# A quantised feed-forward stage: fp32 tiles transposed with the rounding constant in them, normalisation moved to GpSimd, and the stage written out without its loop

**Profile.** The page is one execution under the profiler, slowest core; times in us unless marked ns, Lnnn a source line. Parts: engine busy times, 40 slices in busy tenths (PEclk is TensorE's granted clock), DMA queues, the critical chain, the costliest instruction groups (busy, mean ns, idle before and its releaser), DMA issues. The chain is left out here.

```text
span 1027.5 us, 25098 instructions
## 1 busy us (share of the span) xinstructions
PE 930.1 (91%) x7074; PEld 762.7 (74%) x7074; DVE 768.7 (75%) x2574; ACT 748.8 (73%) x2136; POOL 524.5 (51%) x992
## 2 busy tenths in 40 slices
PE   4999999999999999999999699997999966677775
PEld 3888888888888888888888555546999965344443
DVE  3788888888888888888888645536666684989984
ACT  4788878888888888888888565554555524799996
POOL 3544444445444544444443422364444492788885
PEclk9999999999999999999999889998999988999999
DMA  8100000000000000012000000001111000000001
GB/s 215 38 2 22 21 20 0 20 20 20 0 20 20 20 0 20 20 54 89 0 1 2 22 1 0 1 1 31 32 31 31 21 1 1 11 31 20 31 31 42
DMA packets 26539, 24.78 MB, mean 24 GB/s; under 512 B 5248, under 2 KB 25856, under 8 KB 26496
## 3 DMA queue, kind: packets, MB, share of 16 engines
q1 hardware_dynamic: 26208, 24.26, 8.0%
q10 hardware_dynamic: 288, 0.00, 0.0%
HBM read 20.06 MB, written 4.19 MB: 24 GB/s over the span
## 5 line engine op out<-in xcount | busy, mean ns | idle before, releaser
L375 POOL TENSOR_SCALAR probs<-probs,rowinv 128x128 f32<-128x128 f32 x256 | 96.0, 375 | 290.0 <-DVE rowinv L553 290.0
L678 PE MATMUL bank<-kH,q_st 128*128 128x256 f32 x512 | 148.9, 312 | 3.5 <-DVE q_st L534 2.4
L440 ACT ACTIVATE q_st<-bank 64x256 fp32r<-64x256 f32 x256 | 96.5, 377 | 56.9 <-PE bank L664 53.4
L679 PE MATMUL bank<-kL,q_st 128*128 128x256 f32 x512 | 133.8, 283 | 0.0
L449 ACT ACTIVATE probs<-probs,negmax 128x256 f32<-128x256 f32 x256 | 127.8, 499 | 0.0
L688 PE MATMUL bank<-ident,probs 128*128 128x128 f32 x768 | 126.0, 273 | 1.0 <-DVE probsT L557 0.7
L534 DVE SCALAR_TENSOR_TENSOR q_st<-bank,q_st 64x256 fp32r<-64x256 f32 x256 | 108.1, 422 | 25.1 <-ACT q_st L440 15.6
L376 POOL TENSOR_SCALAR probs<-probs,rowinv 128x256 f32<-128x256 f32 x256 | 123.4, 482 | 0.0
L701 PE MATMUL bank<-probsT,v_sb 128*64 128x256 f32 (+1 forms) x1024 | 111.5, 338 | 1.5 <-DVE oL L512 1.5
L547 DVE CUSTOM_DVE_ANT_0 probs<-bank,mask 128x256 f32<-128x256 f32 x256 | 107.5, 420 | 0.0
L678 PEld LDWEIGHTS bank<-kH,q_st 128*128 128x128 f32 x512 | 97.8, 191 | 5.8 <-DVE q_st L534 3.4
(11 more groups left out here) (234 smaller groups left out, 2768.9 us busy)
## 6 DMA issues: line engine op xcount, KB each, us to landing
x_all<-in_x_dram SPq DMA_DIRECT2D x16, 256.0 KB, 2.8
ctx_sb<-in_ctx_dram SPq DMA_DIRECT2D x16, 256.0 KB, 3.0
ctx<-in_ctx_dram SPq DMA_DIRECT2D x16, 256.0 KB, 2.7
out_dram<-x_all SPq DMA_DIRECT2D x16, 256.0 KB, 2.2
raw<-in_L_xattn_W_q_dram SPq DMA_DIRECT2D x1, 1024.0 KB, 8.2
raw<-in_L_xattn_W_o_dram SPq DMA_DIRECT2D x1, 1024.0 KB, 11.3
raw<-in_L_ffn_w_gate_dram SPq DMA_DIRECT2D x1, 1024.0 KB, 7.5
raw<-in_L_ffn_w_up_dram SPq DMA_DIRECT2D x1, 1024.0 KB, 10.2
```

The source lines that it names most:

```text
L440: act.activation(q_st[rows, p % 2, h, :], q_bank[rows, 0:SEQ], ACT.Copy, scale=DK ** -0.5).then_inc(q_high, 1)
L678: pe.matmul(ps, qt, kH[:, par, :], start=True, stop=False)
L679: i = pe.matmul(ps, qt, kL[:, par, :], start=False, stop=True)
```

**Starting point.**

- time, median of 3 runs: 1030.05 us (1029.66 to 1030.25)
- span of the profiled execution: 1027.5 us (its own time was not taken apart from the runs above)
- instructions in the span: 25098
- TensorE matmul busy: 930.1 us (91%)
- VectorE busy: 768.7 us (75%)
- ScalarE busy: 748.8 us (73%)
- GpSimd busy: 524.5 us (51%)
- mean granted TensorE clock: 0.979

**Computes.**

```python
def _act_quant(x):
    scale = 127.0 / jnp.clip(jnp.max(jnp.abs(x), axis=-1, keepdims=True), 1e-05)
    xq = jnp.clip(jnp.round(x * scale), -128.0, 127.0) / scale
    return x + jax.lax.stop_gradient(xq - x)
def _bitlinear(x, w):
    return jnp.einsum('bsi,oi->bso', _act_quant(x), _weight_quant(w))
def _L1_ffn_ref(x, w_gate, w_up, w_down):          # w_gate, w_up (1024, 256), w_down (256, 1024)
    gate = jax.nn.silu(_bitlinear(x, w_gate))
    up = _bitlinear(x, w_up)
    return _bitlinear(gate * up, w_down)
...
x = x + jnp.tanh(g_xattn[0]) * _L0_xattn_ref(_layernorm(x), ctx_1024, ctx_1024, ...)
x = x + jnp.tanh(g_ffn[0]) * _L0_ffn_ref(_layernorm(x), ...)
x = x + jnp.tanh(g_xattn[1]) * _L1_xattn_ref(_layernorm(x), ctx_1024, ...)
x = x + jnp.tanh(g_ffn[1]) * _L1_ffn_ref(_layernorm(x), w_gate, w_up, w_down)
```

**Modification.** The hidden tile (`zh`) and the input tile (`zxn`) are no longer rounded down to bf16 on GpSimd (`zhq`, `zxq` and both operations go). TensorE transposes the fp32 tiles that still hold the constant, and the constant is taken off where the transposed tile leaves PSUM: on ScalarE for the hidden tile, on VectorE for the input tile. The transposed hidden tile now fills two banks (5 and 6), its copy in SBUF has two buffers, and the down product has one bank (7) where it had two. The layer normalisation moves from ScalarE (scale and bias, with `znm` from GpSimd) to GpSimd (subtract and multiply). In a step of TensorE the two transposes stand ahead of the up product, and the down product is last; the order on GpSimd and ScalarE changes as the diff shows. `loop4` becomes straight-line code. A hunk that only renames semaphores is left out.

```diff
--- before.py
+++ after.py
@@ -59,7 +59,8 @@
         def sem(name):
             return whole.enter_context(nc.semaphore(name))
-        bank = [whole.enter_context(nc.psum_tensor(f"bank{i}", [P, 512], F32)) for i in range(8)]
+        banks = whole.enter_context(nc.psum_tensor("banks", [P, 8, 512], F32))
+        bank = [banks[:, i, :] for i in range(8)]
         x_all = sb("x_all", [P, NT, D])
         ident = sb("ident", [P, P])
         ident16 = sb("ident16", [P, P], BF16)
...
@@ -1165,33 +1166,25 @@
         zmv = sb("zmv", [P, 2], F32, p4)
         zve, zamax, zdq, zsc, zhmax, zhdq, zhsc = (sb(n, [P, 1], F32, p4) for n in (
             "zve", "zamax", "zdq", "zsc", "zhmax", "zhdq", "zhsc"))
-        zrs, znm = sb("zrs", [P, 2], F32, p4), sb("znm", [P, 2], F32, p4)
+        zrs = sb("zrs", [P, 1], F32, p4)
         zdeq = sb("zdeq", [P, 2, 2], F32, p4)
         zrd = sb("zrd", [P, 4], F32, p4)
         zxn = sb("zxn", [P, 2, D], F32, p4)
-        zxq = sb("zxq", [P, D], BF16, p4)
         zxT = sb("zxT", [P, KD, P], BF16, p4)
         zg, zh = sb("zg", [P, FF], F32, p4), sb("zh", [P, 2, FF], F32, p4)
         zd = sb("zd", [P, 2, D], F32, p4)
-        zhq = sb("zhq", [P, 2, FF], BF16, p4)
-        zhT = sb("zhT", [P, KF, P], BF16, p4)
+        zhT = sb("zhT", [P, 2, KF, P], BF16, p4)
         QMAX = 127.0
         stored = [sem("stored0"), sem("stored1")]
-        xq_bank, hT_bank, d_bank = bank[0], bank[5], bank[6:8]
+        xq_bank, hT_banks, d_bank = bank[0], banks[:, 5:7, :], bank[7]
         HALF = KF * P
         turned = (WgT, WuT, WdT)
         def loop4(eng, step):
-
-            for k in range(-4, 2):
+            for k in range(-4, NT + 2):
                 step(0, k)
-            with eng.Fori(0, (NT - 8) // 4) as it:
-                for k in range(2, 6):
-                    step(it * 4, k)
-            for k in range(2, 10):
-                step(NT - 8, k)
         with nc.Block() as block:
             @block.gpsimd
@@ -1204,35 +1197,31 @@
                         pool.sem_inc(pool_goes, 1)
                         pool.tensor_scalar(zve[:, :], zmv[:, 1:2], LN_EPS, 1.0, ALU.add, ALU.mult).then_inc(z_eps, 1)
                         pool.wait_ge(z_eps, nth(n))
-                        pool.tensor_tensor(zrs[:, par:par + 1], zve[:, :], half[:, 0:1], ALU.pow).then_inc(z_rstd, 1)
-                        pool.wait_ge(z_rstd, nth(n))
-                        pool.sem_inc(pool_goes, 1)
-                        pool.tensor_scalar(znm[:, par:par + 1], zmv[:, 0:1], zrs[:, par:par + 1], -1.0, ALU.mult, ALU.mult).then_inc(z_nm, 1)
+                        pool.tensor_tensor(zrs[:, :], zve[:, :], half[:, 0:1], ALU.pow).then_inc(z_rstd, 1)
                     if inside(i0, k, NT):
-                        pool.wait_ge(z_ha, nth(i + 1))
-                        pool.wait_ge(z_hT, nth(i - 1))
-                        pool.sem_inc(pool_goes, 1)
-                        pool.tensor_scalar(zhq[:, k % 2, :], zh[:, k % 2, :], -ROUND, 1.0, ALU.add, ALU.mult).then_inc(z_hb, 1)
-
+                        pool.wait_ge(z_hmax, nth(i + 1))
                         pool.wait_ge(z_res, nth(i - 3))
                         pool.sem_inc(pool_goes, 1)
                         pool.tensor_scalar(zrd[:, k % 4:k % 4 + 1], zhdq[:, :], dmean[:, 0:1], 1.0, ALU.mult, ALU.mult).then_inc(z_rd, 1)
+                    if inside(i0, k + 3, NT):
+                        n, par = i + 4, (k + 3) % 2
+                        pool.wait_ge(z_dq, nth(n))
+                        pool.sem_inc(pool_goes, 1)
+                        pool.tensor_scalar(zxn[:, par, :], zxn[:, par, :], zsc[:, 0:1], ROUND, ALU.mult, ALU.add).then_inc(z_xq, 1)
+                        pool.wait_ge(z_h2, nth(2 * (n - 2)))
+                        pool.sem_inc(pool_goes, 1)
+                        pool.tensor_scalar(zdeq[:, par, :], wmean[:, 0:2], zdq[:, 0:1], 1.0, ALU.mult, ALU.mult).then_inc(z_deq, 1)
+                    if inside(i0, k + 4, NT):
+                        n, par = i + 5, k % 2
+                        pool.wait_ge(z_rstd, nth(n))
+                        pool.wait_ge(z_xT, nth(n - 2))
+                        pool.sem_inc(pool_goes, 1)
+                        pool.tensor_scalar(zxn[:, par, :], x_all[:, i + 4, :], zmv[:, 0:1], zrs[:, 0:1],
+                                           ALU.subtract, ALU.mult).then_inc(z_xn, 1)
                     if inside(i0, k - 2, NT):
                         pool.wait_ge(z_zd, nth(i - 1))
                         pool.sem_inc(pool_goes, 1)
                         pool.tensor_tensor(x_all[:, i - 2, :], x_all[:, i - 2, :], zd[:, k % 2, :], ALU.add).then_inc(z_res, 1)
-                    if inside(i0, k + 3, NT):
-                        n, par = i + 4, (k + 3) % 2
-                        pool.wait_ge(z_dq, nth(n))
-                        pool.sem_inc(pool_goes, 1)
-                        pool.tensor_scalar(zxn[:, par, :], zxn[:, par, :], zsc[:, 0:1], ROUND, ALU.mult, ALU.add).then_inc(z_qa, 1)
-                        pool.wait_ge(z_h2, nth(2 * (n - 2)))
-                        pool.sem_inc(pool_goes, 1)
-                        pool.tensor_scalar(zdeq[:, par, :], wmean[:, 0:2], zdq[:, 0:1], 1.0, ALU.mult, ALU.mult).then_inc(z_deq, 1)
-                        pool.wait_ge(z_qa, nth(n))
-                        pool.wait_ge(z_xT, nth(n - 1))
-                        pool.sem_inc(pool_goes, 1)
-                        pool.tensor_scalar(zxq[:, :], zxn[:, par, :], -ROUND, 1.0, ALU.add, ALU.mult).then_inc(z_qb, 1)
                 pool.memset(rnd[:, :], ROUND).then_inc(t_rnd, 1)
                 loop4(pool, step)
@@ -1255,25 +1244,19 @@
                             act.wait_ge(z_deq, nth(i + 2))
                             act.wait_ge(z_g, nth(2 * (i + 1) + n + 1))
                             act.activation(zg[:, n * 512:(n + 1) * 512], bank[1 + n][:, :], ACT.Silu, scale=zdeq[:, (k + 1) % 2, 0:1]).then_inc(z_silu, 1)
+                    if inside(i0, k - 1, NT):
+                        act.wait_ge(z_hT, nth(i))
+                        act.wait_ge(z_d, nth(i - 2))
+                        act.activation(zhT[:, (k - 1) % 2, :, :], hT_banks.rearrange("p h (k n) -> p (h k) n", n=P), ACT.Copy, bias=-ROUND).then_inc(z_hTs, 1)
                     if inside(i0, k, NT):
                         act.wait_ge(z_hdq, nth(i + 1))
-                        act.activation(zh[:, k % 2, :], zh[:, k % 2, :], ACT.Identity, scale=zhsc[:, 0:1], bias=rnd[:, 0:1]).then_inc(z_ha, 1)
+                        act.activation(zh[:, k % 2, :], zh[:, k % 2, :], ACT.Identity, scale=zhsc[:, 0:1], bias=rnd[:, 0:1]).then_inc(z_hq, 1)
                     if inside(i0, k - 2, NT):
                         act.wait_ge(z_rd, nth(i - 1))
                         act.wait_ge(z_d, nth(i - 1))
                         act.wait_ge(z_res, nth(i - 3))
-                        act.activation(zd[:, k % 2, :], d_bank[k % 2][:, 0:D], ACT.Identity,
+                        act.activation(zd[:, k % 2, :], d_bank[:, 0:D], ACT.Identity,
                                        scale=zrd[:, (k - 2) % 4:(k - 2) % 4 + 1]).then_inc(z_zd, 1)
-                    if inside(i0, k + 3, NT):
-                        n, par = i + 4, (k + 3) % 2
-                        act.wait_ge(z_nm, nth(n))
-                        act.wait_ge(z_qb, nth(n - 2))
-                        act.activation(zxn[:, par, :], x_all[:, i + 3, :], ACT.Identity, scale=zrs[:, par:par + 1],
-                                       bias=znm[:, par:par + 1]).then_inc(z_xn, 1)
-                    if inside(i0, k - 1, NT):
-                        act.wait_ge(z_hT, nth(i))
-                        act.wait_ge(z_d, nth(i - 1))
-                        act.activation(zhT[:, :, :], hT_bank[:, :].bitcast(BF16).rearrange("p (k n) -> p k n", k=KF), ACT.Copy).then_inc(z_hTs, 1)
                 act.activation(warm[:, :], gates[:, 0:1], ACT.Silu)
                 act.wait_ge(t_rnd, 1)
                 loop4(act, step)
@@ -1285,7 +1268,7 @@
                     four, three, two, one = (inside(i0, k + n, NT) for n in (4, 3, 2, 1))
                     par = k % 2
                     if four:
-                        dve.wait_ge(z_nm, nth(i + 4))
+                        dve.wait_ge(z_xn, nth(i + 4))
                         dve.bn_stats(zst6[:, :], x_all[:, i + 4, :])
                         dve.drain()
                         dve.bn_aggr(zmv[:, :], zst6[:, :]).then_inc(z_stats, 1)
@@ -1295,7 +1278,7 @@
                             dve.tensor_copy(flat(turned[w])[:, HALF:2 * HALF], bank[2 + 2 * w][:, :].bitcast(BF16)).then_inc(t_dve, 1)
                     if one:
                         for n in range(2):
-                            dve.wait_ge(z_hb, nth(i))
+                            dve.wait_ge(z_hT, nth(i))
                             dve.wait_ge(z_u, nth(2 * (i + 1) + n + 1))
                             dve.wait_ge(z_silu, nth(2 * (i + 1) + n + 1))
```

(47 more changed lines are left out.)

**After the run.** The kernel now needs 6.7% more time.

The changed kernel takes 1098.97 us (median, 1098.43 to 1099.20) against 1029.86 us before: a ratio of 1.0673, 95% interval 1.0658 to 1.0688, slower by 69.1 us. The span of the profiled execution is 1096.6 us, the execution itself took 1098.77 us.

What follows compares the result with a forecast made beforehand. The prediction took a once-a-tile loop through TensorE's new order to bound the last stage: 6.1 us against 4.52, about 30 tiles, +48 us, drain about -2, start unchanged, given as +45. Predicted 1075 us, range 1063 to 1087.

Steps and rivals of the forecast that it cites:

- A circle over TensorE's order: Last stage: input transposes ahead of up close a once-a-tile loop through VectorE and GpSimd, 6.1 us a tile against 4.52.
- By busy time alone little would move: Last stage: work leaves GpSimd and ScalarE, a little goes to VectorE and TensorE; busy time alone would change little.
- that TensorE's order alone decides: Last stage: TensorE's new order, not busy time, decides the pace; about 30 tiles at 1.6 us more, +48 us.
- its sum of 6.1 us: Last stage: estimated durations round the loop, eviction through scaling, transposes, up and gate-up product, 6.1 us a tile.
- the last part was taken as 2 us shorter: Drain at the end of the last stage: loses a GpSimd rounding of the last hidden tile and some waits, about -2 us.
- 48 less 2 is 46, not 45: Whole kernel: +48 us from the loop and about -2 from the drain, start unchanged, were given as +45 us.
- Straight-line code as nothing: Last stage written out without its loop: taken to cost nothing.
- The way to the other side: Last stage: scale ready before gate ends, loop not binding, VectorE sets the pace, about 1027 us; faster by over 0.2%: 0.06.

**Why the prediction had one of the two circles and missed the size.**

**The main cause.** The changed kernel is 69.1 us slower (1098.97 against 1029.86 us) because in its last stage each tile waits in one of two circular waits, 6.74 us a tile for 4.52. The first runs over TensorE: its program puts the transposes of the next input tile ahead of the up product of this one. The second runs over GpSimd: the normalisation there takes 1.22 us, and VectorE may not start the next statistics, which stand ahead of its gate-up product, before it has ended. With the input transposes put back behind the up product and a second buffer for the statistics, everything else as changed, the kernel took 1032.01 us; with the transposes alone put back 1083.33 us; with the buffer alone 1098.12 us. Of the 69.1 us, 10.8 are TensorE's clock, which falls because TensorE idles in each step: with idle time ahead of the input transposes filled by matmuls whose result nobody reads, the kernel took 1088.15 us.

**A circle over TensorE's order: it is there, and it has the length that was forecast.** The prediction summed, from durations of before, the eviction of one tile, maxima and scale, the scaling on GpSimd, input transposes, hidden transposes, up product and gate-up product until the next eviction: 6.1 us. With the statistics freed, so that only this circle was left, a step at the full clock measured 6.15 or 6.16 us.

**"By busy time alone little would move": right.** With both circles opened, the fp32 transposes and evictions and the normalisation on GpSimd stayed in the kernel and it took 1032.01 us, 0.2% over the kernel before; most steps were 4.70 us.

**The step that failed: that TensorE's order alone decides, and that its sum of 6.1 us is the length of every step.** Two terms were put at nothing without a reason, and the time came out at 1099 us where 1063 to 1087 was given.

- *The clock.* The sum used TensorE's durations at the full clock and held the clock fixed. But TensorE stands idle for 1.48 us a step ahead of the input transposes, and in the stretch from 900 to 1020 us the granted clock was 0.91, where the kernel before had 1.00. In ten steps the transposes and the up product ran at 1.2 GHz (eight transposes in 1.92 us for 1.04) and the step took 7.6 us. With ten such matmuls put into the gap the clock was 1.00 and the kernel took 1088.15 us: the clock cost 10.8 us. The Trainium skill, in "TensorE: Matmul & The Clock Gate", section "HAM oscillation — how this bites in real kernels", describes a kernel whose waits of 3 to 5 us for data between bursts of matmuls lower the clock again and again, and advises to reorder the loop so that TensorE does not wait. The trace shows the same kind of fall, at waits of 1.48 us a step, shorter than the page's.
- *The second circle.* The prediction spoke of work taken off ScalarE and did not mention that the normalisation now runs on GpSimd: it had no duration and no place in the order. It takes 1.22 us there, more than twice what it takes as multiply and add on GpSimd, 0.553 us. On ScalarE, before, it took 0.59 us. And what VectorE's next statistics wait for moved with it: before, they waited for a small GpSimd operation (`znm`, 0.27 us), which had read the statistics early; now for the normalisation itself, 65.5 us of waiting over the stage. That makes a step of 6.37 us at the full clock, 0.27 more than the sum, about 8 us over the stage. With the input transposes put back alone this circle held the steps at 6.37 us, and 54 of the 69 us stayed.

The normalisation on ScalarE, in the kernel before:

```profile
L1271 ACT ACTIVATE zxn<-x_all,znm,zrs x32: 585/589/602, 865.4 to 1006.6; 128x256 f32 x24, 128x256 f32<-128x256 f32 x8
```

Without the fall of the clock the kernel took 1088.15 us, still 1 us outside the range; so neither term alone is the whole miss. The remaining 5 us are small. About 2 us are steps of 6.7 to 7.2 us: four in the kernel with the filled gap, two of them (7.05 and 6.72) plain in the changed kernel. The kernel before written out without its loop has three such steps at the same places, the sixth, thirteenth and twenty-seventh (4.90, 4.89 and 4.89 for 4.54); their cause stays open. About 3 us are the ends of the stage: the last part was taken as 2 us shorter, one more was lost in the prediction's sum (48 less 2 is 46, not 45), and with the later start it came out even.

**Straight-line code as nothing: right.** The kernel before, written out in the same way, took 1029.51 us, ratio 0.9994 (0.9984 to 1.0004).

**The way to the other side** (the scale would be ready before the gate product ends, 1027 us) did not happen: in the last stage TensorE stood idle for 47.8 us ahead of the input transposes, waiting for the tile that GpSimd scales. With both circles opened the kernel took 1032.01 us, so the work taken off GpSimd and ScalarE did not pay even then. The trace of that kernel shows why a step there is 4.70 us: GpSimd's chain from scaling over normalisation (1.22 us) to a small operation (`zrd`) that reads VectorE's last hidden scale runs with hardly a pause, and VectorE, which may not overwrite that scale before, waits 0.51 us for it in most steps, 12.3 us in all. This is read from the trace; no run opened it.

**Why either repair alone gives little.** Two circles of 6.16 and 6.37 us lie side by side. Opening the shorter one, over TensorE, leaves 6.37, without the long steps: 16 us. Opening the longer one leaves 6.16 at the full clock, but there the granted clock over the kernel was 0.955 after 0.963, and thirteen steps were long in place of ten: 1098.12 us. Making the normalisation 0.67 us shorter on GpSimd gave nothing, with the same 6.15 us and the same thirteen long steps (1099.85 us, one execution).

**What to carry to other kernels.**

In a software pipeline with fixed programs, follow every wait once round: sum the durations from an instruction back to itself one step later, for each circle, and compare the largest with the fullest engine. When an operation moves to another engine, ask what its old and new form let go of, and when; a buffer that is freed later can close a second circle, which hides much of what a repair of the first would give. If the longest circle leaves TensorE idle in each step, price its matmuls at the lower clock too.

**What the runs showed of the hardware.**

GpSimd's two-operation form on 128x256 fp32 depends on which operations they are: multiply and add with one per-row scalar and a constant 482 ns, with two per-row scalars 553 ns, subtract and multiply with two per-row scalars 1222 ns. Whether it is the subtraction or its place as the first of the two was not tried. The fast form has a fixed part and a small one that grows with the columns: with one per-row scalar it takes 268 ns for one column (`zrd`), 375 ns for 128 and 482 ns for 256 (lines 376 and 377 of the changed kernel), which is 107 ns for every 128 columns, 0.84 ns a column. The subtract form takes 669 ns more than multiply and add on the same tile, 2.6 ns a column more if that grows with the columns, an estimate. The Trainium skill, "GPSIMD Engine Reference", section "3.1 Elementwise — side-by-side cycle accounting", gives about 1.8 cycles an element at 1.2 GHz as the best case of a tight loop. By that 128 elements would be 192 ns and 256 would be 384 ns, estimates from the page. The traces differ from it both ways: 107 ns for 128 columns more in the fast form, and 1222 ns in all for 256 in the subtract form.

Ten matmuls of 128x256 in bf16 whose result nobody reads made this kernel 10.8 us faster, by holding the granted clock at 1.00 where it had been 0.91.

Straight-line code and a loop of four steps ran equally fast (1029.51 and 1029.94 us) with steps that were mostly even in one and mostly alternated between 4.2 and 5.0 us in the other.
